# Copies of the rotated queries moved ahead of a head's first exponential, and the split of a batch's second half of rows moved one step earlier

## The edit

The call that copies the rotary queries with exchanged blocks (`between`, that is `rotate`) comes ahead of the first of a head's four exponentials instead of ahead of the third. The split of the second half of a batch's rows comes in step 23 of 32 instead of step 24, on ScalarE (`rows_high`) and on GpSimd (`rows_low`). The same table of steps serves both engines; nothing else differs.

```diff
-PX_SPLIT = {(c, sh): HEADS * (c - 1) + (17, 24)[sh] for c in range(1, BATCHES) for sh in range(2)}
+PX_SPLIT = {(c, sh): HEADS * (c - 1) + (17, 23)[sh] for c in range(1, BATCHES) for sh in range(2)}
...
                 def softmax_exp(m, between):
                     for k, i in enumerate(ORDER):
-                        if k == 2:
+                        if k == 0:
                             between()
                         if 0 <= m < N:
```

## The computation

```python
c_q = hidden_states @ w_q_down
q_rope = apply_rope((c_q @ w_q_up_rope)...)          # 64 columns a head
c_kv = hidden_states @ w_kv_down
k_rope = apply_rope(hidden_states @ w_k_rope)
q_lat = einsum('bhsd,hdr->bhsr', q_nope, wuk)
scores = (q_lat . c_kv + q_rope . k_rope) / sqrt(192)   # causal
probs = softmax(scores)
out = (probs . c_kv . wuv) @ w_out
```

## Baseline

| what | value |
|---|---|
| median of 3 runs | 2492.07 us (2489.64 to 2493.57) |
| the profiled execution, its own time | 2491.58 us |
| its span in the profile | 2489.6 us |
| TensorE busy | 2429.2 us, 98% |
| VectorE busy | 1725.1 us, 69% |
| ScalarE busy | 1501.9 us, 60% |
| GpSimd busy | 570.7 us, 23% |

### One profiled run, no edit

One profiled execution on the slowest core, in us unless ns is written; L12 is line 12 of the kernel. 1 busy time (PEld: TensorE's weight loads), 2 busy tenths in 40 slices (PEclk: granted clock), 3 DMA queues, 4 the chain that ended last, 5 costly groups with the idle time before them and its releaser, 6 DMA issues.

```text
span 2489.6 us, 37466 instructions
## 1 busy us (share of the span) xinstructions
PE 2429.2 (98%) x13464; PEld 2101.7 (84%) x13464; DVE 1725.1 (69%) x3603; ACT 1501.9 (60%) x3213; POOL 570.7 (23%) x476
## 2 busy tenths in 40 slices
PE   8999999999999999999999999999999999989998
PEld 6888888888888888888888888888888888868886
DVE  4566666656777775666777765566777777778786
ACT  5655556665666665555665665656665666656764
POOL 3211101220122222221121231311122211264452
PEclk9999999999999999999999999999999999999999
DMA  8354444444332245433323245335323343442233
GB/s 318 109 163 147 145 163 144 154 146 143 115 105 92 98 137 181 136 105 123 110 93 103 96 154 189 115 114 173 106 77 106 108 138 106 133 144 83 88 111 110
DMA packets 168983, 322.40 MB, mean 129 GB/s; under 512 B 20320, under 2 KB 78432, under 8 KB 166240
## 3 DMA queue, kind: packets, MB, share of 16 engines
q1 hardware_dynamic: 168800, 320.00, 38.6%
HBM read 250.74 MB, written 69.21 MB: 129 GB/s over the span
## 4 chain that ended last, share of the span: by engine, by line
PE 84%; ACT 7%; DVE 5%; POOL 2%; issue 1%; POOLq 0%; DVEq 0%; ACTq 0%
PE ps L736 25%; PE ps L602 10%; PE ps L750 9%; PE ps L816 5%; PE ps L586 5%; PE ps L619 5%; PE ps L710 2%; PE ps L673 2%; PE ps L672 2%; PE ps L674 2%; PE ps L671 2%; PE ps L670 2%; PE ps L790 2%; PE ps L700 2%; PE ps L770 2%
## 5 line engine op out<-in xcount | busy, mean ns | idle before, releaser
L736 PE MATMUL ps<-wvo,outT 128*128 128x512 f32 x3072 | 744.2, 396 | 8.5 <-DVE cq L1304 4.2
L736 PEld LDWEIGHTS ps<-wvo,outT 128*128 128x128 f32 x3072 | 566.4, 188 | 139.1 <-issue 13.7
L939 ACT ACTIVATE prob<-ps,nmax 128x512 f32<-128x512 f32 (+3 forms) x512 | 267.7, 525 | 358.3 <-DVE nmax L1249 354.2
L1324 DVE TENSOR_TENSOR y<-ps,y 128x512 f32<-128x512 f32 x512 | 329.6, 680 | 66.1 <-PE ps L736 62.7
L1615 POOL TENSOR_TENSOR r_turn<-r_turn,sin 128x512 f32<-128x512 f32 x64 | 82.8, 1293 | 951.8 <-ACT r_turn L918 951.8
L602 PE MATMUL ps<-cq,wabs 128*128 128x512 f32 x1152 | 297.1, 402 | 0.5 <-DVE cq L1304 0.5
L946 ACT ACTIVATE prob<-prob,rinv 128x512 f32<-128x512 f32 (+3 forms) x512 | 246.2, 552 | 59.1 <-DVE rinv L1495 59.1
L750 PEld LDWEIGHTS ps<-pT,kv 128*128 128x128 f32 x1536 | 244.8, 188 | 33.8 <-DVE y L1324 5.8
L750 PE MATMUL ps<-pT,kv 128*128 128x512 f32 (+3 forms) x1536 | 263.4, 320 | 7.7 <-DVE y L1324 5.1
L1249 DVE TENSOR_REDUCE nmax<-ps 128x1 f32<-128x512 f32 (+3 forms) x512 | 251.6, 491 | 17.5
L602 PEld LDWEIGHTS ps<-cq,wabs 128*128 128x128 f32 x1152 | 207.5, 189 | 39.3 <-issue 0.7
(11 more groups left out here) (174 smaller groups left out, 4550.3 us busy)
## 6 DMA issues: line engine op xcount, KB each, us to landing
wvo<-keep_o SPq DMA_DIRECT2D x192, 512.0 KB, 5.3
wabs<-keep_q SPq DMA_DIRECT2D x288, 192.0 KB, 2.5
keep_o<-wvo SPq DMA_DIRECT2D x64, 512.0 KB, 5.3
wv_raw<-wvp SPq DMA_DIRECT2D x16, 1152.0 KB, 6.9
keep_q<-wabs SPq DMA_DIRECT2D x96, 192.0 KB, 2.8
pw_raw<-wdm SPq DMA_DIRECT2D x30, 512.0 KB, 3.6
wq_raw<-wqp SPq DMA_DIRECT2D x32, 256.0 KB, 2.7
y<-x SPq DMA_DIRECT2D x4, 2048.0 KB, 11.1
```

The costliest lines, as they stand in the source:

```text
L736: last = nc.tensor.matmul(dst, outT[oi][:, p % 2, hh, P * i:P * i + P], wvo[wi][:, hh, SEQ * g:SEQ * g + SEQ], start=(hh == 0 and c == 0), ...
L939: nc.scalar.activation(prob[:, PCOL[i]:PCOL[i] + P * (i + 1)], ps[:, bk, c0:c0 + P * (i + 1)], ACT.Exp, bias=nmax[:, i:i + 1], accum_out=r ...
L1324: nc.vector.tensor_tensor(dst, full(name), dst, ALU.add).then_inc(drained[bank_of(name)], 1)
```

## On the chip

The changed kernel takes 2471.53 us (median of 4 runs, 2470.70 to 2472.67), where the kernel before took 2490.93 us beside it.

The account below looks back on a forecast made before the run. The prediction took TensorE, busy nearly without a break, to bound the kernel, with only its few waits to win back. Its terms, 5.0 + 2.6 + 2.0 = 9.6 us, gave 2482.5 us, 8 times in 10 between 2475.5 and 2489 us.

Parts of the forecast that it names:

- what happens on ScalarE: In even steps, copies end at 1031.33, delaying the first exponential by 0.9 us; the four end some 1.4 us earlier.
- what that is worth to TensorE: Mostly slack, but projected pieces are reached sooner: 2 us counted of 4.2 us of TensorE's waits for them.
- the lower clock: TensorE's lower level around GpSimd waits at second-half first projections: 1.3 us counted for each, 2.6 us more gained.
- the split: Rows split one step earlier, in an odd step without GpSimd rotation: 5.0 us plus 2.6 us, 7.6 us in all.
- the two waits: TensorE at a second half's first projection, waiting for GpSimd's low weight part: 2.5 us each, both go, 5.0 us.
- the slower way: Delayed first exponential reaches next step's transposes: 0.9 us in 15 first-batch even steps, 13.5 us, giving 2496 us; slower: 0.06.

## Looking back

### Why the prediction was right in direction and wrong in size

**The main cause.** Most of the gain comes from ScalarE's copies of the rotary queries: 2.36 us of work that was moved, in 62 even steps (a step is one head of one batch, 32 steps a batch), into time in which ScalarE stood idle for the first row maximum. In 60 of these steps its exponentials end 1.45 us sooner, and the work behind them in its list comes sooner with them. With the copies moved alone the kernel took 2475.23 us against 2493.01 us (0.66% of the 0.83%). With the whole change made and ScalarE held for 1.5 us behind the exponentials it took 2489.71 us against 2493.01 us. By the starts of TensorE's matmuls, the steps that had gained 14.0 us then gained 0.1 us, though the rotation came as early as ever; the 6.8 us that the earlier split of the rows gives stayed, but 2.5 us were lost in two steps where the change had gained nothing and 0.8 us near the start, where the traces differ whatever the kernel.

**Right: what happens on ScalarE.** The prediction said that the first exponential would start 0.9 us later and the four would end 1.4 us earlier; in the step that it looked at, 0.98 and 1.46 us were measured.

**Wrong: what that is worth to TensorE.** The prediction called the 1.4 us mostly TensorE's slack and counted 2 us, half of the 4.2 us that the profile lists as TensorE's waits for the projected pieces of the next batch. Set against each other matmul by matmul, the two traces give 14.0 us: 4.4 us in the odd steps behind step 2 of a batch, 3.8 us in steps 28, 60 and 92, 3.8 us in the even steps from 2 to 24, and 2.0 us in six other even steps with a piece. This is the term that failed, and it failed because it was bounded by one line of the list of waits. Even that line was worth all of its 4.2 us and not half: nothing of it is left. And a late ScalarE also lengthened waits that the list puts down to VectorE's additions to the output (5.1 us before, 3.2 us with the change, 5.1 us again with ScalarE held), and it caused waits of about 0.2 us, eleven times in the first batch alone, that no list shows, because they lie inside stretches counted as busy. TensorE's busy time fell by 6.0 us with the same matmuls; 1.35 us of that are the lower clock told of below. The Trainium skill ("Trainium Kernel Development and Optimization", Best Practices) advises not to judge by the matmul busy share how far TensorE is from its roofline; this trace agrees as far as it goes, with 98% before and 98% after a gain of 0.8%.

**About right in sum: the split.** TensorE waited twice for GpSimd's low part of a weight piece, at the first projection of a second half of rows. The prediction counted 5.0 us for the two waits and 2.6 us for the lower clock behind both, 7.6 us in all. The traces show 4.02 and 2.78 us, 6.8 us in all; with the split moved alone the kernel took 2485.04 us against 2493.01 us. Only one of the two waits had the lower clock behind it: there the 24 matmuls of 256 columns took 4.22 us where they take 2.87 us after the change, 1.35 us more, as eleven in a row started 0.21 us apart instead of 0.12 us. The stretch of 63 us around the other wait shows a granted clock of 1.00. And the terms overlap: with the copies moved alone, these waits fell from 5.0 to 2.4 us.

**Did not come: the slower way.** The delay of the first exponential was to reach the next step's transposes, 0.9 us in each of 15 even steps of the first batch. Eleven of those steps got 0.2 us shorter instead: the normalising, whose rows the transposes read, waits for the reciprocal and so for the fourth exponential, and that ended sooner.

**Why the list counts.** The Trainium skill ("PSUM — Partial Sum Buffer", Engine vs sequencer instructions) states that ScalarE, VectorE and GpSimd take their instructions strictly in order. The runs here agree: with copies that nobody reads put ahead of a cast, the cast started 4.3 us after the matmuls that it reads from had ended (with the change alone, 3.1 us), and TensorE waited 0.87 us for it.

### What to carry to other kernels

Where an in-order engine stands idle ahead of an instruction, look further down its list for work that is ready by then: as far as it fits into the gap it is free, and all that stood behind it comes sooner, even if the first instruction starts a little later. To size such a move, don't take the wait that names the moved work; take everything that stands behind it on that engine, and ask at each of TensorE's steps whether an operand or a PSUM bank from that list came last. Waits too short for the list add up when they come in every step.

### What the runs showed of the hardware that was not expected

Two like waits of TensorE, of 2.5 us each by the list, both at the first projection of a second half of rows, had unlike consequences for its clock. Around the first, from 1037 to 1100 us in the kernel before, the granted clock was 0.97. Around the second, in the same kernel (busy times by engine, then granted clock):

```profile
1530.00:1593.00 63.00, 60.41 (x343) 53.24 (x342) 39.03 (x82) 36.94 (x86) 12.99 (x9) 1.00 0.36 120
```

It was 1.00, 2.4 GHz throughout, though TensorE's busy time has the same gap; after the first wait the matmuls ran for a while at the lower of the two levels, 1.2 GHz. So in one execution the lower clock cost 1.35 us behind one of two like waits, and nothing behind the other. Near the start of the kernel, where the change does little, the granted clock differs between the two profiled executions as well, 0.95 before and 0.90 after:

```profile
60.00:92.00 32.00, 28.49 (x195) 26.44 (x194) 15.47 (x37) 22.27 (x53) 11.02 (x8) 0.95 0.33 117
```

```profile
60.00:93.50 33.50, 30.28 (x200) 27.85 (x198) 16.38 (x38) 22.86 (x54) 11.22 (x9) 0.90 0.36 117
```

That is the 0.93 us by which step 1 is longer after the change. The change has no part in it: with the split alone moved, whose lists are those of the kernel before up to step 23, the same stretch as after the change shows 0.90 and step 1 is longer by 0.98 us; with ScalarE held behind the exponentials, whose list up to there is the changed one, step 1 is shorter than before the change by 0.44 us. The start of step 0 lies 0.9 to 1.2 us later in all five other traces than in that of the kernel before, so that too belongs to the execution and not to the change.
